# Weighted rows as two f32r parts in one product, and 16 dense blocks, in a four-layer graph kernel

**Trace summary.** The page is one execution under the profiler, slowest core; times in us unless marked ns, Lnnn a source line. Parts: engine busy times, 40 slices in busy tenths (PEclk is TensorE's granted clock), DMA queues, the critical chain, the costliest instruction groups (busy, mean ns, idle before and its releaser), DMA issues.

```text
span 3948.6 us, 53773 instructions
## 1 busy us (share of the span) xinstructions
PE 3419.6 (87%) x18533; PEld 2750.2 (70%) x18533; DVE 1830.6 (46%) x6219; ACT 1066.8 (27%) x2821; POOL 2203.5 (56%) x2149
## 2 busy tenths in 40 slices
PE   6777888878888888799999999788888888799999
PEld 5655666656565656578788888677777776688887
DVE  5556667766666666433333333233323333333333
ACT  3553445444444444300000000000000001333232
POOL 6526776766677767666666666566666666100000
PEclk8888989999989999999999999899999999899999
DMA  5235667666666656655555555655555554444443
GB/s 172 86 135 170 186 181 215 192 184 202 190 183 187 208 181 185 195 164 166 155 162 160 162 159 159 201 155 156 156 154 157 154 159 131 139 150 141 171 165 117
DMA packets 323710, 655.85 MB, mean 166 GB/s; under 512 B 63284, under 2 KB 186384, under 8 KB 323438
## 3 DMA queue, kind: packets, MB, share of 16 engines
q1 hardware_dynamic: 218702, 369.23, 27.9%
q0 software_dynamic: 102800, 281.26, 25.6%
q10 hardware_dynamic: 1936, 1.84, 0.1%
HBM read 484.10 MB, written 168.01 MB: 165 GB/s over the span
## 4 chain that ended last, share of the span: by engine, by line
PE 66%; DVE 10%; another core or an unknown queue 10%; issue 6%; ACT 3%; DMA 3%; POOL 2%; SPq 0%; DVEq 0%; ACTq 0%
PE PS L1734 19%; PE PS L1696 14%; PE PS L1760 13%; PE PS L1645 3%; PE PS L1656 3%; PE PS L1623 2%; PE PS L1525 2%; PE PS L1633 2%; PE PS L1526 2%; PE PS L1674 2%; DMA G<-T,idx 1%; DVE soh L1186 1%; POOL G L1818 1%; DVE M L1087 1%
## 5 line engine op out<-in xcount | busy, mean ns | idle before, releaser
L1818 POOL DMA_INDIRECT G<-T,idx x2034 | 2082.9, 1024 | 1110.9 <-issue 440.2
L1734 PE MATMUL PS<-G,M 128*128 128x256 f32 (+1 forms) x4068 | 1316.5, 408 | 180.1 <-DMA G<-T,idx 50.0
L1734 PEld LDWEIGHTS PS<-G,M 128*128 128x128 f32 x4068 | 748.9, 201 | 351.4 <-issue 127.6
L1696 PE MATMUL PS<-H,aw 128*128 128x256 f32 x3332 | 933.7, 390 | 0.0
L1089 DVE TENSOR_SCALAR M<-iot,dlo,wD 128x128 f32<-128x128 f32 x1152 | 393.0, 359 | 858.6 <-PE PS L1734 617.3
L1696 PEld LDWEIGHTS PS<-H,aw 128*128 128x128 f32 x3332 | 641.2, 197 | 83.1
L1760 PE MATMUL PS<-HH,cr 128*128 128x512 f32 x2401 | 548.7, 391 | 8.0 <-DVE cr L1254 7.8
L1760 PEld LDWEIGHTS PS<-HH,cr 128*128 128x128 f32 x2401 | 452.0, 189 | 105.1 <-issue 8.1
L1424 ACT CAST atp<-PS 128x512 bf16<-128x512 f32 (+1 forms) x637 | 363.3, 572 | 483.5 <-PE PS L1645 373.8
L1645 PE MATMUL PS<-soh,doh 128*128 128x256 bf16 x1225 | 293.2, 290 | 90.1 <-issue 38.8
L1087 DVE TENSOR_SCALAR M<-iot,dlo 128x128 f32<-128x128 f32 x882 | 249.2, 290 | 93.4 <-PE PS L1734 60.2
(11 more groups left out here) (225 smaller groups left out, 3048.3 us busy)
## 6 DMA issues: line engine op xcount, KB each, us to landing
aw<-AW SPq DMA_DIRECT2D x238, 448.0 KB
AT<-atp SPq DMA_DIRECT2D x588, 128.0 KB
br<-AT SPq DMA_DIRECT2D x84, 896.0 KB, 4.8
AW<-awp SPq DMA_DIRECT2D x204, 256.0 KB
G<-T,idx POOLq DMA_INDIRECT x2034
T<-H SPq DMA_DIRECT2D x96, 128.0 KB
X<-in_x SPq DMA_DIRECT2D x8, 768.0 KB, 6.8
T<-tst SPq DMA_DIRECT2D x48, 128.0 KB
```

The lines of the kernel that those rows point to most:

```text
L1696: ins = e.matmul(ps, aw[n_ % NAW][:, s_ % 7, :], H[:, s_, :], start=s_ == 0, stop=s_ == NBK - 1)
L1734: e.matmul(ps, M[m % NM][:, :], G[slot][:, 0:wide_], start=p == 1 and c == 0, stop=c == NC - 1).then_inc(s_mm, 1)
L1818: e.indirect_dma_start(G[slot][:, 0:D], None, TAB[p][0:N, :], bass.IndirectOffsetOnAxis(ap=idx[:, k // NC, k % NC:k % NC + 1], axis=0)).th ...
```

**Timings so far.**

- time, median of 3: 3937.12 us (3936.33 to 3940.24)
- the profiled execution: 3950.42 us, its span 3948.6 us
- granted TensorE clock, mean of the span: 0.942
- busy, PE / PEld: 3419.6 us (87%) / 2750.2 us (70%)
- busy, DVE / ACT / POOL: 1830.6 us (46%) / 1066.8 us (27%) / 2203.5 us (56%)

**Computes.**

```python
edge_index = jnp.stack([src, dst])           # E = 106,250 edges, dst sorted; N = 6,250 nodes, 256 features
x = _layernorm(x + _L0_gnn_ref(...))          # attention over the first N edges
x = _layernorm(x + _L1_gnn_ref(...))          # pass one:   norm[e] * (x @ W)[src[e]] summed into dst[e]
x = _layernorm(x + _L2_gnn_ref(...))          # passes two and three:
    def gcn_layer(x, row, col, w, W, b, n):
        x = x @ W
        deg = jax.ops.segment_sum(w, col, num_segments=n)
        dinv = jnp.where(deg > 0, jax.lax.rsqrt(deg), jnp.zeros((), x.dtype))
        norm = dinv[row] * w * dinv[col]
        return jax.ops.segment_sum(norm[:, None] * x[row], col, num_segments=n) + b
    h = jax.nn.relu(gcn_layer(X, row, col, w, W1, b1, n))
    h = jax.nn.relu(gcn_layer(h, row, col, w, W2, b2, n))
x = _layernorm(x + _L3_gnn_ref(...))          # the fourth sum: over src, of (x @ W.T)[dst]
```

**Modification.** In passes two and three the one-hot carries no weight any more and is written as f32r. ScalarE multiplies the gathered rows by their weights into the left half of a buffer R (f32r, which rounds); VectorE computes the weighted rows again and subtracts the rounded half, into the right half. One f32r product of 512 columns adds both halves to two halves of a PSUM bank, and after the block a further operation ("rest") adds the second half. R has three buffers. 16 blocks are dense and 33 gathered; aw has four buffers, not five. A gather's buffer comes free when VectorE has made the right half. The turned blocks have two buffers xT instead of four from pass three on.

```diff
@@ -24,7 +24,7 @@
 NK = NBK * NC
 NPR = 25
 NPOS = NPR + 1
-ND = 17
+ND = 16
 NB0 = NBK - ND
 PITCH = 17
 CB, NB = 2, 4
@@ -43,8 +43,8 @@
 DEGREE_AT, ROOT_AT = 35, 41
 EARLY_AT = ((7, 13, 14), (30, 36, 37), (37, 43, 44))
 NSG, PB_ = 13, 7
-NAW = 5
-FILL_B, FILL_C = 1840, 600
+NAW, NR = 4, 3
+FILL_B, FILL_C = 952, 644
 
 
 class Lane:
@@ -166,12 +166,16 @@
 
     V_, S_, T_ = [], [], []
     for k, b in complete(p):
+
+        rest = ("rest",) if b < NB0 else ("none",)
         if p == 2:
-            V_.append((k, ("sum", b)))
-            S_.append((k + 1, ("relu", b)))
-            k += 2
+            for name in ("sum", *rest):
+                V_.append((k, (name, b)))
+                k += 1
+            S_.append((k, ("relu", b)))
+            k += 1
         else:
-            first = {1: ("wmask", "wdeg", "sum"), 3: ("bias", "sum")}[p]
+            first = ("wmask", "wdeg", "sum") if p == 1 else ("bias", *rest, "sum")
             for name in (*first, "stat", "aggr", "vpe"):
                 V_.append((k, (name, b)))
                 k += 1
@@ -587,7 +591,6 @@
         early = ExitStack()
         sb = tiles(early)
         win = sb("win", [P, 3, HC * P], I32)
-        keyi = sb("keyi", [P, EC], I32)
         fst, rowi = sb("fst", [P, 2], I32), sb("rowi", [P, 1], U32)
         fstf, row98, o98, part, thr = (sb(n_, [P, 1]) for n_ in ("fstf", "row98", "o98", "part", "thr"))
         irep16 = sb("irep16", [P, 16, 6], BF16)
@@ -607,6 +610,7 @@
         off98, pi = sb("off98", [P, 1]), [sb(f"pi{i}", [P, 1], I32) for i in range(3)]
         st98, sti = sb("st98", [P, 1]), sb("sti", [P, 1], U32)
         degI, dkI = sb("degI", [P, NBK]), sb("dkI", [P, NBK])
+        keyi = sb("keyi", [P, EC], I32)
         early.close()
         late = ExitStack()
         sb = tiles(late)
@@ -630,6 +634,7 @@
         wdoh = [sb(f"wdoh{i}", [P, 3, P, CB], BF16) for i in range(NB)]
         awp = [sb(f"awp{i}", [P, 512]) for i in range(3)]
         fill = sb("fill", [P, FILL_B])
+        pay2 = sb("pay2", [P, NBK, 2, NC], BF16)
 
         pieces = ExitStack()
         sb = tiles(pieces)
@@ -638,14 +643,17 @@
         sb = tiles(passes)
         slots, slotb = sb("slots", [P, NBK, NC]), [sb(f"slotb{i}", [P, NC], BF16) for i in range(2)]
         clb = [sb(f"clb{i}", [P, 5, NPOS], BF16) for i in range(2)]
-        pay2, payw = sb("pay2", [P, NBK, 2, NC], BF16), sb("payw", [P, ND, 3, NC], BF16)
+        payw = sb("payw", [P, ND, 3, NC], BF16)
         wrest = sb("wrest", [P, ND, NC])
         cell = sb("cell", [P, NBK, NC], BF16)
         lowerb, onesb, identb = (sb(n_, [P, P], BF16) for n_ in ("lowerb", "onesb", "identb"))
         fill2 = sb("fill2", [P, FILL_C])
         W2 = sb("Wt1", [P, 2, D])
         G = [sb(f"G{i}", [P, D + 1]) for i in range(NG)]
-        M = [sb(f"M{i}", [P, P]) for i in range(NM)]
+        onehots = ExitStack()
+        M = [tiles(onehots)(f"M{i}", [P, P]) for i in range(NM)]
+        onehots.close()
+        Mr = [sb(f"Mr{i}", [P, P], F32R) for i in range(NM)]
         idx = sb("idx", [P, NBK, NC], U32)
         dlo, wD = sb("dlo", [P, NBK, NC]), sb("wD", [P, NBK, NC])
         iot, ident, ones = sb("iot", [P, P]), sb("ident", [P, P]), sb("ones", [P, P])
@@ -658,7 +666,13 @@
         b1, b2 = (sb(f"bc{i}", [P, D]) for i in range(2))
         hb = [sb(f"hb{i}", [P, D]) for i in range(3)]
         atl, atr, wtmp = hb
-        xT = [sb(f"xT{i}", [P, 2, P]) for i in range(NX)]
+        xT = [sb(f"xT{i}", [P, 2, P]) for i in range(NX // 2)]
+        R = [sb(f"R{i}", [P, 2 * D], F32R) for i in range(NR - 1)]
+
+        turned2 = ExitStack()
+        xT += [tiles(turned2)(f"xT{i}", [P, 2, P]) for i in range(NX // 2, NX)]
+        turned2.close()
+        R.append(sb(f"R{NR - 1}", [P, 2 * D], F32R))
         tot, bad, ok = sb("tot", [P, 1]), sb("bad", [P, 1]), sb("ok", [P, 2])
         rt = [sb(f"rt{i}", [P, NBK]) for i in range(4)]
         rs = rt
@@ -675,6 +689,7 @@
         at = {}
         s_io, s_tr, s_xt, s_pj, s_ev = sem("s_io"), sem("s_tr"), sem("s_xt"), sem("s_pj"), sem("s_ev")
         s_mm, s_nt, s_st, s_wn, s_tot = sem("s_mm"), sem("s_nt"), sem("s_st"), sem("s_wn"), sem("s_tot")
+        s_rw = sem("s_rw")
         s_dg, s_ds, s_sqd, s_ex, s_sq, s_nm, s_hid = (sem(n_) for n_ in ("s_dg", "s_ds", "s_sqd", "s_ex", "s_sq", "s_nm", "s_hid"))
         s_rk, s_pm, s_ce, s_pc, s_ar = sem("s_rk"), sem("s_pm"), sem("s_ce"), sem("s_pc"), sem("s_ar")
         s_wg, s_kw, s_wc, s_dn, s_lo, s_hi = (sem(n_) for n_ in ("s_wg", "s_kw", "s_wc", "s_dn", "s_lo", "s_hi"))
@@ -716,6 +731,23 @@
         def project_with(n):
 
             return n // 2 if n < 2 * NBK else n - NBK
+
+        def places(n):
+
+            return NX if n < turn_at(3, 0) else NX // 2
+
+        def xT_of(n):
+            return xT[n % places(n)]
+
+        def slot_free(w, n):
+
+            m = n - NG - 2 * NBK
+            if m < 0:
+                w.wait_ge(s_tr, n - NG + 1)
+            elif m < NK:
+                w.wait_ge(s_mm, m + 1)
+            else:
+                w.wait_ge(s_v, at["low", m])
 
         def batch_end(n):
 
@@ -1034,6 +1066,8 @@
 
             def follow(p, step):
                 kind, b = step
+                if kind == "none":
+                    return
                 i = PLACE[p][b]
                 hbi = hb[i % 3][:, :]
                 sl = slice(b, b + 1)
@@ -1056,8 +1090,13 @@
                         w.wait_ge(s_tr, turn_at(4, 0))
                     done(e.scalar_tensor_tensor(out=hbi, in0=sums(p, b), scalar=d2[:, sl], in1=b2[:, :],
                                                 op0=ALU.mult, op1=ALU.add), ("bias", b))
+                elif kind == "rest":
+
+                    after(("sum", 2, b) if p == 2 else ("bias", b))
+                    done(e.scalar_tensor_tensor(out=hbi, in0=PA[b % 2][:, D:2 * D], scalar=d2[:, sl], in1=hbi,
+                                                op0=ALU.mult, op1=ALU.add), ("rest", p, b))
                 elif kind == "sum" and p == 3:
-                    after(("bias", b))
+                    after(("rest", 3, b) if b < NB0 else ("bias", b))
                     done(e.scalar_tensor_tensor(out=X[:, b, :], in0=hbi, scalar=0.0, in1=X[:, b, :],
                                                 op0=ALU.max, op1=ALU.add), ("sum", 3, b))
                 elif kind == "sum":
@@ -1086,8 +1125,15 @@
                 if p == 1:
                     ins = e.tensor_scalar(M[m % NM][:, :], iot[:, :], dlo[:, b, c:c + 1], None, ALU.is_equal)
                 else:
-                    ins = e.tensor_scalar(M[m % NM][:, :], iot[:, :], dlo[:, b, c:c + 1], wD[:, b, c:c + 1], ALU.is_equal, ALU.mult)
+                    ins = e.tensor_scalar(Mr[m % NM][:, :], iot[:, :], dlo[:, b, c:c + 1], None, ALU.is_equal)
                 done(ins, ("M", m))
+                if p > 1:
+
+                    slot, _ = gather_of(pass_gather(p, k))
+                    both = R[m % NR]
+                    w.wait_ge(s_rw, m - NK + 1)
+                    done(e.scalar_tensor_tensor(out=both[:, D:2 * D], in0=G[slot][:, 0:D], scalar=wD[:, b, c:c + 1],
+                                                in1=both[:, 0:D].bitcast(F32), op0=ALU.mult, op1=ALU.subtract), ("low", m))
 
             def degrees(i):
 
@@ -1315,9 +1361,9 @@
             def turned(i):
 
                 w.wait_ge(s_tr, i + 1)
-                if i >= NX:
-                    w.wait_ge(s_pj, project_with(i - NX) + 1)
-                e.copy(xT[i % NX][:, :, :].rearrange("p t n -> p (t n)"), turns(i)[:, 0:D]).then_inc(s_xt, 1)
+                if i >= places(i):
+                    w.wait_ge(s_pj, project_with(i - places(i)) + 1)
+                e.copy(xT_of(i)[:, :, :].rearrange("p t n -> p (t n)"), turns(i)[:, 0:D]).then_inc(s_xt, 1)
 
             def rows(b):
 
@@ -1367,7 +1413,7 @@
             def follow(p, step):
                 kind, b = step
                 if kind == "relu":
-                    w.wait_ge(s_v, at["sum", 2, b])
+                    w.wait_ge(s_v, at["rest", 2, b] if b < NB0 else at["sum", 2, b])
                     hbi = hb[PLACE[2][b] % 3][:, :]
                     e.activation(hbi, hbi, ACT.Relu).then_inc(s_hid, 1)
                 elif kind == "root":
@@ -1405,6 +1451,16 @@
                 w.wait_ge(s_v, at["wn", 5])
                 w.wait_ge(s_mm, k - NG + 1)
                 e.copy(G[slot][:, D:D + 1], wD[:, k // NC, k % NC:k % NC + 1]).then_inc(s_wc, 1)
+
+            def weighted_rows(p, k):
+
+                m = MOFF[p] + k
+                slot, arrived = gather_of(pass_gather(p, k))
+                w.wait_ge(s_g[slot], arrived)
+                w.wait_ge(s_mm, m - NR + 1)
+                if m < NK + NR:
+                    w.wait_ge(s_pj, project_at(2, NBK))
+                e.activation(R[m % NR][:, 0:D], G[slot][:, 0:D], ACT.Copy, scale=wD[:, k // NC, k % NC:k % NC + 1]).then_inc(s_rw, 1)
 
             def behind_(step):
                 if step[0] == "cells":
@@ -1439,9 +1495,14 @@
```

(35 more changed lines are left out.)

**After the run.** The edit cost 2.5% of the run time.

The changed kernel takes 4037.55 us (median of 8; 4032.99 to 4042.49), the kernel before 3936.72 us beside it: ratio 1.0254, 95% interval 1.0243 to 1.0265. It is 101 us slower, where 99 us less had been forecast.

A forecast was written before the change was run, and what follows sets the result against it. It took TensorE as the bound before and GpSimd's gathers after: 1188 x 1.34 + 36 = 1628 us for passes two and three, 94 us less, and perhaps 5 us less in pass one, giving 3838 us (3765 to 3900).

The forecast's parts named there:

- TensorE bounds the passes: Passes two and three before the change: TensorE sets their time, with 1239 us of products in about 1722 us.
- A product of 512 columns in f32r costs 0.229 us, the work falls by 265 us: TensorE in passes two and three: 0.229 us against 0.43 us for 256 f32 columns; products take 975 us in all.
- GpSimd's floor is 1.25 us, and a chunk will take 1.34 us: Passes two and three after the change: unhindered gathers start every 1.25 us; 1.34 us is estimated, against 1.49 us before.
- 36 more gathers: GpSimd in passes two and three: 1188 gathers in all after the change, 1485 us at 1.25 us each.
- VectorE's added work stretches a part of the gathers: Passes two and three: 0.42 us more a chunk, less some 0.07, lengthens some gathers and holds buffers at ends of blocks.
- The strongest way to a slower kernel: three row buffers leave no overlap: Passes two and three: weighting, one-hot with right half and product run serially, 1.58 us a chunk, 4128 us; slower: chance 0.05.

**Why the prediction was wrong.**

The prediction gave 3838 us (3765 to 3900), and the kernel took 4037.55 us where the kernel before takes 3936.72 us. The main cause: the gathers hold the two passes, in the kernel before too, so lighter work for TensorE shortened nothing, while the change added 36 gathers and made each take longer. GpSimd's own time for a gather, its work and the 0.30 us that always follow, went from 0.964 + 0.30 = 1.264 us to 1.000 + 0.30 = 1.300 us; 1188 x 1.300 - 1152 x 1.264 = 88 us, against 98 us measured for the two passes, and its waits for a free buffer stayed near 0.22 us a gather. What shows that the gathers hold the passes: without every third gather the kernel before fell to 0.936 of its time and the changed one to 0.898; then the changed kernel is 4% faster than the other, so its gain in TensorE is real and lay hidden. These two runs don't tell GpSimd's own pace from the late signals of TensorE that come with the gathers (last section), which became fewer in them, about 120 in place of about 270.

- *TensorE bounds the passes.* This step failed. I took 1239 us of products out of 1722 us, filled the rest with "turns, projections, degree products and some waits", and called that a bound. A share of 94% busy in pass two looked like proof, but recorded matmuls overlap and stretch to fill a wait: with a third of the gathers left out, the same TensorE work took 764 and 679 us a pass, not 852 and 834 us. The Trainium skill (page Trainium Kernel Development and Optimization, section Performance Expectations) calls matmul busy time a bad metric for how close a kernel is to its roofline; this case agrees, since 94% busy left 10% of pass two to be had. So TensorE's work alone needs at most 764.4 + 679.2 = 1444 us, GpSimd's own time is 1152 x 1.264 = 1456 us, and the passes took 1687 us: the two engines had about the same load, and neither fills the passes by itself.
- *A product of 512 columns in f32r costs 0.229 us, the work falls by 265 us.* No run measures the price alone. TensorE's busy time did fall, from 377.9 to 326.5 us in the same 400 us, and over the two passes without a third of the gathers from 1431 to 1218 us, 213 us less. But with all gathers in place it shortened nothing.
- *GpSimd's floor is 1.25 us, and a chunk will take 1.34 us.* This term was mis-sized: a chunk took 1.52 us in pass two and 1.48 us in pass three. The floor was read from gathers in a row that wait for nothing. Over the passes of the kernel before, a gather had 0.964 us of work, 0.30 us that always follow, and 0.22 us of waits for a buffer. The estimate of 1.34 us let 0.15 us of the old 1.49 us go, and I gave no reason from the waits. They didn't go: idle time for one gather, the 0.30 us with it, was 0.522 us before and 0.527 us after. The rows to weigh were GpSimd's own time over the whole pass, and what its waits hang on.
- *36 more gathers.* The sum has them at 1.34 us each, 48 us. The kernel before with 16 dense blocks instead of 17 and nothing else took 35 us more (ratio 1.0089), about 1 us each net of the dense products that go. So this term was not too small; it is the saving set against it that didn't come.
- *VectorE's added work stretches a part of the gathers.* The mechanism was right. The mean of a gather rose from 964 to 1000 ns, and without the right halves it was 962 ns. In the changed kernel the 862 gathers that ran beside the new operation took 1.016 us in the mean, the other 326 took 0.955 us. The Trainium skill (page SBUF — State Buffer, section Who interferes with whom) says that a VectorE instruction with two SBUF inputs contends with a GpSimd instruction that reads SBUF. The new operation reads G and R, and the gather reads its row numbers idx, all in SBUF; the longer gathers agree, though no run here shows the port itself. But with the right halves left out only 16 us came back (ratio 1.0212 in place of 1.0254), because the gathers then idled for 0.548 us each. That is also why the 88 us above can't be read as the price of the longer gathers: what they save, waits take up in part.
- *The strongest way to a slower kernel: three row buffers leave no overlap.* It named a time for a chunk (1.58 us) near the one measured (1.52 and 1.48 us), yet its mechanism is refuted. With the same three buffers and the same steps a chunk took 1.10 us once a third of the gathers was left out, and seven row buffers and seven one-hots in pass two left that pass at 912 us (904 us in the changed kernel).

Of the 101 us, then, 35 us are shown for the dense block that became gathered and 16 us for the right halves. The rest, some 50 us, shows in one comparison: the changed kernel without right halves and the kernel before with 16 dense blocks make the same 1188 gathers, with 962 and 966 ns of work each, but idle for 0.548 and 0.509 us, 46 us in sum. Between them lie, among others, ScalarE's weighting, the f32r product with its one-hot, and the clock: TensorE had 1.2 GHz in 454 of 1785 us of the passes after, and in 138 of 1687 us before. The runs exclude as its cause the number of row buffers in pass two, the place of the row steps in the order of VectorE and ScalarE (made five chunks ahead in pass two, the kernel took 1.0262 of the time of the kernel before), and the loads of the dense weights with the number of their buffers (left out, the changed kernel stayed at 1.0214). Two instead of four buffers for turned blocks can't be the whole of it, since they hold in pass three alone, and more than half of the difference, 24 of 40 us, lies in pass two (890.2 against 865.9 us). Which part of the rest is ScalarE's step, which the clock and which those two buffers was not tried and stays open.

**What to carry to other kernels.**

Before work is taken from an engine that looks full, work out for each serial resource, a gather queue above all, its own time for one step, its work and the gap that always follows, and set it beside the time of the step. Here that was 1.264 of 1.486 us for GpSimd and at most 1444 of 1687 us for TensorE: where two resources are that close, to lighten one promises little. Busy and idle time together prove nothing, since they add up to the step on any engine. A cheap test is to leave out a part of that resource's work in both kernels: it shows whether the passes hang on it, and what the change is worth behind it; ask then what else went with the work left out. Here the one block moved from the dense to the gathered path cost 35 us over two passes, and a VectorE operation with two SBUF inputs for each gather made the gathers 0.04 us longer.

**What the runs showed of the hardware.**

TensorE's ends reach the other engines late at times, in both kernels. In the changed kernel the transposing products (L1563, L1564) are recorded at 2029.0 to 2029.5 us, and ScalarE's copy, which waits for L1564's semaphore, starts at 2037.17 us, when the trace has that semaphore's update (2037.15 us); the update of the eight degree products of 2028.07 us is at 2035.05 us. TensorE meanwhile waits for the copy, and GpSimd for its buffers. Timeline of the changed kernel (start us, us, engine and line, [idle before <- releaser]; "remote" stands for a releaser that the profile didn't find):

```profile
2028.07 0.95 PE L1735 MATMUL PS<-big 128*128 128x49 bf16 x8
2029.04 0.33 PE L1563 MATMUL PS<-ident,hb 128*128 128x128 f32 x1
2029.21 0.27 PE L1564 MATMUL PS<-ident,hb 128*128 128x128 f32 x1
...
2035.57 0.95 POOL L1881 DMA_INDIRECT G<-T,idx  x1 [0.30 <-issue]
2037.17 0.37 ACT L1366 COPY xT<-PS 128x256 f32<-128x256 f32 x1 [6.52 <-remote]
2037.59 1.22 PE L1586 MATMUL PS<-Wt,xT 128*128 128x256 f32 x2 [6.36 <-ACT xT L1366]
...
2039.93 1.14 POOL L1881 DMA_INDIRECT G<-T,idx  x1 [3.42 <-DVE Mr L1128]
```

Stretches of over 2 us without any update from TensorE, though a product that makes one is recorded, number about 270 in the two passes, before as after. With a third of the gathers left out they are about 120 in each kernel; without the loads of the dense weights, about 250. So they go with the gathers and not with those loads. Whether the array starts late or the signal travels late, the trace doesn't say, and what causes it stays open.
